# VectorE's bit patterns and one operand of each small LayerNorm step moved to PSUM

### What is the reference?

```python
def fake_quant(x, scale, zp):
    q = clip(round(x / scale + zp), 0, 255)
    return (q - zp) * scale

# layernorm(x) = (x - mean) / sqrt(var + 1e-5), over the last axis
x = x + tanh(g_xattn) * matmul(fake_quant(layernorm(x)), fake_quant(ctx))      # LN1
n = layernorm(x)                                                               # LN2
w_l = dequant_kbit(qweight, lut4, 4)   # bitplanes: 32 weights' bit p in one int32 word; lut of 16 levels per row
w_h = dequant_kbit(qweight, lut8, 8)
mask = norm(n, axis=-1) > 64
x = x + tanh(g_ffn) * (where(mask, n @ w_h.T, n @ w_l.T) + bias)
# x: (2, 1024, 2048) f32, ctx: (2, 2048, 2048) f32, weights 2048 x 2048
```

### What was edited?

The eight bit patterns lie in PSUM behind the masks (`bit_of`); bit 0 is taken by one operation that shifts the words and ANDs them with the first pattern, read from PSUM, instead of with a constant. Of each small step of LN1 and LN2 one operand or the result lies in PSUM (`lnp`, `mv1`, `moments`), the other in SBUF. The root's refinement multiplies in another order, and LN2's variance is taken as offset squared less the mean square, for each tile of the pair alone, so that two steps fewer depend on one another.

```diff
--- before.py
+++ after.py
@@ -149,7 +149,7 @@
         der = sb("der", [P, 12], F32)
         RS1, RS2, TX, TF, ALPHA, C1, C2, CC1, CC2, SS, TFN = range(11)
         flag = sb("flag", [P, 1], I32)
-        byte_bits = sb("byte_bits", [P, 8], I32)
+        byte_bits = sb("byte_bits", [P, 1], I32)
         ident = sb("ident", [P, P], F16)
         ident32 = sb("ident32", [P, P], F32)
         ones = sb("ones", [P, NC], F16)
@@ -160,10 +160,11 @@
 
         sums = sb("sums", [P, 2, NT, CH], F32)
         unread = sb("unread", [P, NC], F16)
-        moments = sb("moments", [P, 2, NT], F32)
-        shift = sb("shift", [P, 2, NT], F32)
-        mv = sb("mv", [P, 2, NT, 2], F32)
+        shift = sb("shift", [P, NT], F32)
+        mv2 = sb("mv2", [P, NT, 2], F32)
         ln = sb("ln", [P, 4, NT], F32)
+        EPS_VAR, ROOT, HALF, GAIN = range(4)
+        INV, ERR, RSTD, MEAN_R, OFF, NEG_VAR = range(6)
         lq = sb("lq", [P, 2, NT], F32)
         lnx = sb("lnx", [P, 2, NT], F32)
         lut = sb("lut", [P, OT, LEVELS], F32)
@@ -179,6 +180,11 @@
         mk = pb("mk", [P, 1024], I32)
         mk_words = mk[:, 0:768].rearrange("p (b s w) -> p b s w", b=3, s=4)
         mk_bytes = mk[:, 0:768].bitcast(U8).rearrange("p (b n) -> p b n", b=3)
+
+        bit_of = mk[:, 768:776]
+        lnp = mk[:, 784:784 + 6 * NT].bitcast(F32).rearrange("p (a t) -> p a t", a=6)
+        mv1 = mk[:, 816:816 + 2 * NT].bitcast(F32).rearrange("p (t m) -> p t m", m=2)
+        moments = mk[:, 832:832 + 2 * NT].bitcast(F32).rearrange("p (m t) -> p m t", m=2)
 
         par_in, lut_in, bias_in = sem("par_in"), sem("lut_in"), sem("bias_in")
         qw_in = [sem(f"qw_in{g}") for g in range(2)]
@@ -430,7 +436,7 @@
                     if c or t:
 
                         act.wait_ge(x1_squared, NT * c + t)
-                    A.activation(unread[:, :], xs[:, t, c * NC:(c + 1) * NC], ACT.Square, bias=shift[:, 0, t:t + 1],
+                    A.activation(unread[:, :], xs[:, t, c * NC:(c + 1) * NC], ACT.Square, bias=shift[:, t:t + 1],
                                  accum_out=sums[:, 1, t, c:c + 1]).then_inc(x1_squared, 1)
 
             def w_copy(n, halves=range(2)):
@@ -576,8 +582,9 @@
 
 
             dve.wait_ge(bits_set, 1)
-            for n in range(1, 8):
-                step(V.tensor_scalar(byte_bits[:, n:n + 1], byte_bits[:, 0:1], n, None, ALU.logical_shift_left))
+            for n in range(8):
+                a = step(V.tensor_scalar(bit_of[:, n:n + 1], byte_bits[:, 0:1], n, None, ALU.logical_shift_left))
+            after(a)
 
             dve.wait_ge(par_in, 16)
             step(V.reciprocal(col(RS1), par[:, S1:S1 + 1]))
@@ -623,8 +630,9 @@
                     n = 4 * (g - 1) - 1
                     dve.wait_ge(pool_leaf_made, pool_made(n, pool_leaves(n)[-1]))
                     dve.wait_ge(act_leaf_made, act_made(n, act_leaves(n)[-1]))
+                low = bit_of[:, 0:1].rearrange("p (t w) -> p t w", t=1).broadcast_to([P, 2, WORDS])
                 for s in range(8):
-                    i = V.tensor_scalar(b0[:, g % 2, :, s], qw[:, g % 2, :, 0], s, BITS, ALU.logical_shift_right, ALU.bitwise_and)
+                    i = V.scalar_tensor_tensor(b0[:, g % 2, :, s], qw[:, g % 2, :, 0], s, low, ALU.logical_shift_right, ALU.bitwise_and)
                     if s < 7:
                         step(i)
                     else:
@@ -636,7 +644,7 @@
                 if n:
                     dve.wait_ge(selected, SELECTS * n)
                 words = qw[:, (o // 2) % 2, o % 2:o % 2 + 1, 1:4].rearrange("p a b w -> p b a w").broadcast_to([P, 3, 4, WORDS])
-                bits = byte_bits[:, 4 * h:4 * h + 4].rearrange("p (a s c) -> p a s c", a=1, c=1).broadcast_to([P, 3, 4, WORDS])
+                bits = bit_of[:, 4 * h:4 * h + 4].rearrange("p (a s c) -> p a s c", a=1, c=1).broadcast_to([P, 3, 4, WORDS])
                 V.tensor_tensor(mk_words[:, :, :, :], words, bits, ALU.bitwise_and).then_inc(masks_made, 1)
                 dve.wait_ge(masks_made, n + 1)
                 yield
@@ -690,27 +698,27 @@
                 for j in range(4):
                     a = step(V.bn_stats(st1[:, t, j], xs[:, t, j * NC:(j + 1) * NC]))
                 after(a)
-                step(V.bn_aggr(mv[:, 0, t], st1[:, t].rearrange("p a n -> p (a n)")))
-
-            def normal(w, n, t, between=lambda: None):
-
-                after(own.n)
-                V.tensor_scalar(ln[:, 0, t], mv[:, w, t, 1], EPS, None, ALU.add).then_inc(var_ready, 1)
+                step(V.bn_aggr(mv1[:, t], st1[:, t].rearrange("p a n -> p (a n)")))
+
+            def root_of(n, t, between=lambda: None):
+
                 between()
                 dve.wait_ge(root_ready, n)
-                after(step(V.reciprocal(ln[:, 2, t], ln[:, 1, t])))
-                after(step(V.tensor_tensor(ln[:, 3, t], ln[:, 2, t], ln[:, 2, t], ALU.mult)))
-                after(step(V.tensor_tensor(ln[:, 3, t], ln[:, 3, t], ln[:, 0, t], ALU.mult)))
-                after(step(V.tensor_scalar(ln[:, 3, t], ln[:, 3, t], -0.5, 1.5, ALU.mult, ALU.add)))
-                after(step(V.tensor_tensor(ln[:, 3, t], ln[:, 3, t], ln[:, 2, t], ALU.mult)))
+                after(step(V.reciprocal(lnp[:, INV, t], ln[:, ROOT, t])))
+                after(step(V.tensor_tensor(ln[:, HALF, t], ln[:, EPS_VAR, t], lnp[:, INV, t], ALU.mult)))
+                after(step(V.tensor_tensor(lnp[:, ERR, t], ln[:, HALF, t], lnp[:, INV, t], ALU.mult)))
+                after(step(V.tensor_scalar(ln[:, GAIN, t], lnp[:, ERR, t], -0.5, 1.5, ALU.mult, ALU.add)))
+                after(step(V.tensor_tensor(lnp[:, RSTD, t], ln[:, GAIN, t], lnp[:, INV, t], ALU.mult)))
 
             def normal_q1(n, t):
                 after(own.n)
-                V.tensor_scalar(shift[:, 0, t], mv[:, 0, t, 0], -1.0, None, ALU.mult).then_inc(shift_ready, 1)
-                normal(0, n, t)
-                after(step(V.tensor_scalar(lq[:, 0, t], ln[:, 3, t], col(RS1), None, ALU.mult)))
-                after(step(V.tensor_tensor(ln[:, 2, t], mv[:, 0, t, 0], lq[:, 0, t], ALU.mult)))
-                V.tensor_scalar(lq[:, 1, t], ln[:, 2, t], -1.0, par[:, Z1:Z1 + 1], ALU.mult, ALU.add).then_inc(ln_ready, 1)
+                V.tensor_scalar(ln[:, EPS_VAR, t], mv1[:, t, 1], EPS, None, ALU.add).then_inc(var_ready, 1)
+                V.tensor_scalar(shift[:, t], mv1[:, t, 0], -1.0, None, ALU.mult).then_inc(shift_ready, 1)
+                dve.wait_ge(shift_ready, n)
+                root_of(n, t)
+                step(V.tensor_scalar(lq[:, 0, t], lnp[:, RSTD, t], col(RS1), None, ALU.mult))
+                after(step(V.tensor_tensor(lnp[:, MEAN_R, t], shift[:, t], lnp[:, RSTD, t], ALU.mult)))
+                V.tensor_scalar(lq[:, 1, t], lnp[:, MEAN_R, t], col(RS1), par[:, Z1:Z1 + 1], ALU.mult, ALU.add).then_inc(ln_ready, 1)
 
             def q1_clip(n):
                 by = n not in ACT_SCALES
@@ -738,14 +746,18 @@
                 dve.wait_ge(x1_added, NT * (CH - 1) + pair[-1] + 1)
                 dve.wait_ge(x1_squared, NT * (CH - 1) + pair[-1] + 1)
                 after(step(V.tensor_reduce(moments[:, :, t], sums[:, :, t, :], AX.X, ALU.add)))
-                after(step(V.tensor_scalar(mv[:, 1, t, :].rearrange("p t m -> p m t"), moments[:, :, t], 1.0 / D, None, ALU.mult)))
-                after(step(V.tensor_tensor(shift[:, 1, t], mv[:, 1, t, 0], shift[:, 0, t], ALU.add)))
-                after(step(V.tensor_tensor(shift[:, 1, t], shift[:, 1, t], shift[:, 1, t], ALU.mult)))
-                step(V.tensor_tensor(mv[:, 1, t, 1], mv[:, 1, t, 1], shift[:, 1, t], ALU.subtract))
-                normal(1, n, t, between)
-                after(step(V.tensor_scalar(lnx[:, 0, t], ln[:, 3, t], NSCALE, None, ALU.mult)))
-                after(step(V.tensor_tensor(ln[:, 2, t], mv[:, 1, t, 0], lnx[:, 0, t], ALU.mult)))
-                V.tensor_scalar(lnx[:, 1, t], ln[:, 2, t], -1.0, None, ALU.mult).then_inc(ln_ready, 1)
+                step(V.tensor_scalar(mv2[:, t, :].rearrange("p t m -> p m t"), moments[:, :, t], 1.0 / D, None, ALU.mult))
+                after(step(V.scalar_tensor_tensor(lnp[:, OFF, t], moments[:, 0, t], 1.0 / D, shift[:, t], ALU.mult, ALU.add)))
+                for m in pair:
+                    off = lnp[:, OFF, m:m + 1]
+                    a = step(V.scalar_tensor_tensor(lnp[:, NEG_VAR, m:m + 1], off, off, mv2[:, m, 1:2], ALU.mult, ALU.subtract))
+                after(a)
+                V.tensor_scalar(ln[:, EPS_VAR, t], lnp[:, NEG_VAR, t], -1.0, EPS, ALU.mult, ALU.add).then_inc(var_ready, 1)
+                dve.wait_ge(var_ready, n)
+                root_of(n, t, between)
+                step(V.tensor_scalar(lnx[:, 0, t], lnp[:, RSTD, t], NSCALE, None, ALU.mult))
+                after(step(V.tensor_tensor(lnp[:, MEAN_R, t], mv2[:, t, 0], lnp[:, RSTD, t], ALU.mult)))
+                V.tensor_scalar(lnx[:, 1, t], lnp[:, MEAN_R, t], -NSCALE, None, ALU.mult).then_inc(ln_ready, 1)
 
             def n_low(t, u):
```

### Where does the old version spend its time?

How to read it: one execution, slowest core, us unless ns; L and a number is a source line. 1 busy time by engine, 2 the same in 40 slices (tenths; PEclk the granted TensorE clock), 3 DMA queues, 4 the chain that set the end, 5 groups by cost and what they waited for, 6 DMA issues and landing times.

```text
span 263.0 us, 3075 instructions; the slowest of 8 cores (254.8 to 263.0 us)
## 1 busy us (share of the span) xinstructions
PE 192.6 (73%) x1056; PEld 102.4 (39%) x1056; DVE 232.2 (88%) x328; ACT 171.6 (65%) x189; POOL 192.2 (73%) x145
## 2 busy tenths in 40 slices
PE   0005279599779599944769992997995698988694
PEld 0005234235234334533654632553551453543351
DVE  4589699639999979899999999999999999999951
ACT  2315989649969953388896569579644774929430
POOL 2769689576987997057737568999919999899700
PEclk9999999959999979985598997799999799999799
DMA  4999968999990100000000001010100101001111
GB/s 76 311 324 327 290 198 214 294 327 325 298 311 1 42 5 2 4 0 0 0 2 0 2 0 40 0 44 0 41 2 0 40 0 40 2 0 40 40 42 40
DMA packets 13510, 24.50 MB, mean 93 GB/s; under 512 B 2736, under 2 KB 3760, under 8 KB 12976
## 3 DMA queue, kind: packets, MB, share of 16 engines
q1 hardware_dynamic: 13488, 24.19, 29.7%
HBM read 22.09 MB, written 2.10 MB: 92 GB/s over the span
## 4 chain that ended last, share of the span: by engine, by line
DVE 42%; PE 28%; issue 15%; POOL 6%; DMA 4%; ACT 3%; SPq 1%; DVEq 0%; ACTq 0%
DVE leaf L661 24%; PE acc L898 21%; DMA xs<-x 4%; DVE b L627 3%; DVE mk L640 3%; POOL leaf L309 3%; DVE area L754 3%; DVE st L691 3%; POOL w_hl L302 2%; PE acc L916 2%; POOL area L326 1%; PE acc L918 1%; PE acc L917 1%; PE tp L843 1%; ACT unread L433 1%
## 5 line engine op out<-in xcount | busy, mean ns | idle before, releaser
L661 DVE COPY_PREDICATED leaf<-mk,leaf 128x1024 f32<-128x1024 uint8 (+1 forms) x119 | 142.6, 1240 | 2.2 <-issue 0.3
L309 POOL TENSOR_SCALAR leaf<-b,lutd,lut 128x1024 f32<-128x1024 uint8 x91 | 117.8, 1304 | 28.8 <-DVE leaf L661 21.4
L898 PE MATMUL acc<-area,q_area 128*128 128x512 f16 x256 | 63.2, 412 | 10.6 <-issue 9.4
L399 ACT ACTIVATE leaf<-b,lut,lutd 128x1024 f32<-128x1024 uint8 x37 | 43.7, 1236 | 12.7 <-DVE leaf L661 8.1
L302 POOL TENSOR_TENSOR w_hl<-leaf,w_hl 128x1024 f16<-128x1024 f32 (+1 forms) x17 | 33.7, 1984 | 16.3 <-ACT w_hl L450 16.3
L898 PEld LDWEIGHTS acc<-area,q_area 128*128 128x128 f16 x256 | 26.3, 105 | 46.0 <-issue 20.0
L424 ACT ACTIVATE area<-area,par,der 128x2048 uint8<-128x2048 f32 (+1 forms) x16 | 32.7, 2084 | 5.6 <-PE acc L898 2.9
L450 ACT ACTIVATE w_hl<-leaf 128x1024 f16<-128x1024 f32 (+1 forms) x18 | 17.1, 958 | 22.6 <-DVE leaf L661 22.6
L843 PE MATMUL tp<-ident,w_hl 128*128 128x128 f16 x256 | 20.1, 239 | 15.5 <-POOL w_hl L302 15.5
L828 PE MATMUL acc<-ident,area 128*128 128x128 f16 x64 | 7.5, 311 | 27.9 <-DVE area L718 27.9
L916 PE MATMUL acc<-area 128*128 128x512 f16 x64 | 25.2, 394 | 2.7 <-ACT area L441 2.3
(11 more groups left out here) (88 smaller groups left out, 231.9 us busy)
## 6 DMA issues: line engine op xcount, KB each, us to landing
area<-ctx SPq DMA_DIRECT2D x16, 1024.0 KB, 10.3
xs<-x SPq DMA_DIRECT2D x4, 1024.0 KB, 12.2
out<-q_area SPq DMA_DIRECT2D x8, 256.0 KB, 2.0
qw<-planes SPq DMA_DIRECT2D x4, 256.0 KB, 4.8
lut<-lut SPq DMA_DIRECT2D x1, 64.0 KB, 3.9
par<-par SPq DMA_DIRECT2D x1, 3.0 KB, 3.0
bia<-bias SPq DMA_DIRECT2D x1, 4.0 KB, 14.7
```

Source lines behind the costliest of these rows:

```text
L309: G.tensor_scalar(leaf[:, i], b0_bytes(n), lutd[:, n // 2, i:i + 1], lut[:, n // 2, 2 * i:2 * i + 1], ALU.mult, ALU.add).then_inc(pool_lea ...
L399: A.activation(first_leaf(n) if i == 0 else leaf[:, i], b0_bytes(n), ACT.Identity, bias=lut[:, n // 2, 2 * i:2 * i + 1], scale=lutd[:, n / ...
L661: V.copy_predicated(L[dst][:, part], mk_bytes[:, bit - 1, part], L[src][:, part]).then_inc(selected, 1)
L898: last = T.matmul(acc[:, t], q1T[:, t, k], q2[:, c % 2, k], start=k == 0, stop=k == KT - 1)
```

### What were the times without the change?

| what | value |
|---|---|
| median of 3 runs | 266.65 us (265.38 to 268.31) |
| profiled execution | 264.83 us, span 263.0 us on the slowest core |
| busy: VectorE (DVE) | 232.2 us (88%) |
| busy: TensorE (PE) | 192.6 us (73%) |
| busy: GpSimd (POOL) | 192.2 us (73%) |
| busy: ScalarE (ACT) | 171.6 us (65%) |
| chain that ended last | DVE 42%, PE 28%, issue 15%, POOL 6% |
| predicated copies (L661) | 142.6 us, 119 instructions, mean 1240 ns |
| mask step (L640), 128x768 | 18.1 us, 16 instructions, mean 1133 ns, median 966 ns |
| bit 0 (L627), 128x128 | 14.4 us, 32 instructions, mean 521 ns |
| adding a chunk to x (L727), 128x512 with an operand in PSUM | 11.6 us, 16 instructions, mean 743 ns |
| LN2's low part (L754), 128x512 f16 from PSUM and SBUF | two in a row at 119.50 us, between LN2's steps: 1.27 us |
| GpSimd's leaves (L309), 128x1024 | 117.8 us, 91 instructions, mean 1304 ns |

### Did it help?

Faster: a run takes 3.5% less time than it did.

The changed kernel takes 256.22 us (median of 10 runs, 255.04 to 259.34) against 265.7 us in the same ten rounds: a ratio of 0.965, 95% interval 0.961 to 0.9689. That is 9.5 us less; 5.6 us less were forecast.

A forecast was written before the change was run, and what follows sets the result against it. VectorE was taken to bind from 139 us, TensorE before 103 us. LN 3.2 us plus bit 0 3.2 us made 6.4 us, less 0.8 us for costs: 261.0 us forecast, between 257.5 and 265.0.

The forecast's parts named there:

- the new bit 0 step: Shift-and-AND of two tensors taking bit 0: estimated at 0.31 us for 128 columns, 2.4 us for eight.
- the end: Stretch behind VectorE's selections, from 232 us, where the chain runs through GpSimd and TensorE; no saving was named there.
- LN2, 3.2 us: Second LN's second pair: four steps of 0.90 to 1.05 us fall to 0.16 us each, saving 3.2 us.
- the shorter chain: Fewer dependent steps in the second LN: brings little, as VectorE instructions stay 14 per pair; no size given.
- Bit 0, 3.2 us: Two bit 0 groups behind 139 us: 1.6 us saved in each, 3.2 us together.
- PSUM's price, 0.8 us taken off: PSUM reads may slow the 16 mask steps and small steps, and GpSimd may not follow wholly: 0.8 us off.
- The rival that went the other way: Mask step at 1.4 us adds 4.3 us behind 139 us; bit 0 nothing, LN half: near 269.5 us; slower overall 0.05.
- What was not seen: the mask step: 16 mask steps, 0.97 us at the median: no gain named, only a possible small cost from PSUM reads.
- the bit 0 group near 66 us: Bit 0 group before 103 us: hidden under TensorE, whose first-product matmuls bind there; nothing expected.

### Why the prediction had the direction right and the size wrong

**What bounds.** The prediction said that VectorE sets the pace from 139 us on, and that its small LN steps and the steps taking bit 0 wait for GpSimd's running instruction where both tensors lie in SBUF. This was right and is the main cause of the outcome. (GpSimd's free share in that stretch, read as 14%, is 16%: it is busy for 39.42 of 47 us.) With only the LN operands put back in SBUF the kernel took 259.45 us, with only bit 0's pattern put back 260.33 us, with only the mask step's put back 260.04 us, against 256.22 us with all in PSUM; with all put back and the new arithmetic kept it took 264.7 us, near the 265.63 us of before. What failed is the sum: the new bit 0 step was priced too high (2.4 us for eight, measured 1.66), 0.8 us was taken off for costs that did not come, and the end was put at nothing (measured 1.1). On the slowest cores of the two traced executions the parts are 3.5 us for LN2's second pair, 0.5 us between the pairs, 4.7 us for the bit 0 groups, 1.1 us at the end and 0.7 us ahead of LN2; they come to 10.5 us, where the medians differ by 9.5.

The Trainium skill states the rule in "SBUF — State Buffer", section "Who interferes with whom": a VectorE instruction with two SBUF inputs contends with a GpSimd instruction that reads SBUF, the later one waits until the other is done, and with at most one SBUF input, outside the two-port modes, there is no contention. The trace agrees: the first product of the root's refinement took 0.90 us with both tensors in SBUF and 0.16 us with one in PSUM.

**LN2, 3.2 us.** Nearly right: in the mean of the cores the stretch from the second pair's reduction to the last low part fell from 20.24 to 16.66 us, 3.6 us, of which 3.4 came back when the operands alone went back to SBUF (20.08 us). That the shorter chain brings little was a slight miss: it took 0.5 to 0.7 us off the stretch between the two pairs' reductions, with the operands in either place.

**Bit 0, 3.2 us: the term that was sized most wrongly.** The prediction priced the new step at 0.31 us and eight of them at 2.4 us, as if they ran one after another. They record 0.28 us each but start 0.2 us apart, and a group takes 1.66 us; that is all of the error in this term. The same shows in the kernel before: eight of the old steps took 1.17 us where nothing held them up, less than the 1.7 us (eight times 0.211) that the prediction took for the least. On the slowest core the two groups fell from 3.97 and 4.04 us to 1.67 and 1.65, 4.7 us instead of 3.2. On other cores the old groups took 1.2 to 4.1 us, and the mean saving of the eight was 2.6 us, less than forecast. The metric counts the slowest core, which in this execution had both at 4; with the old step put back into the changed kernel every core had both at 3.9 to 4.0, and the kernel took 260.43 us, 4.2 more.

**PSUM's price, 0.8 us taken off.** There was none: the mask step's median went from 0.966 to 0.961 us, and the small LN steps stay near 0.16 us. The rival that went the other way, a mask step of 1.4 us, did not come about.

**What was not seen: the mask step.** The forecast gave it no gain, since its median showed no wait, and behind 139 us none of them did wait in the kernel before. Its share is real because the waits pass on: with bit 0 freed and the mask pattern in SBUF, the mask step behind it took 2.75 us instead of 0.96. Group and mask step together then took 4.3 us, where the slowest core before took 4.8 and 4.9, so bit 0 in PSUM without the mask pattern keeps some 0.5 us of its 2.3 us per group. Putting the LN's, bit 0's or the mask step's operands back costs 3.2, 4.1 and 3.8 us, 11.1 us together, where all of them brought 9.5; each of these is uncertain by 2 us or more, so that the parts overlap is shown by the group and its mask step, not by this sum.

**The end, 1.1 us not forecast.** In the kernel before, TensorE's granted clock fell to half, 1.2 GHz, for 3.4 us behind the last mask step on all eight cores; after, it stayed until TensorE's last matmul on all. Stretches of the trace, columns length, busy us of TensorE, its weight loads, VectorE, ScalarE and GpSimd, then the clock and DMA; first the kernel before, then after:

```profile
242.00:246.20 4.20, 1.80 (x14) 0.78 (x13) 4.13 (x6) 2.14 (x5) 4.20 (x4) 1.00 0.00 0
246.20:250.00 3.80, 3.80 (x16) 1.88 (x17) 3.70 (x7) 2.11 (x3) 2.33 (x2) 0.55 0.18 69
```

```profile
233.00:237.00 4.00, 2.29 (x16) 1.03 (x14) 3.83 (x6) 2.57 (x5) 3.10 (x4) 1.00 0.00 0
237.00:241.00 4.00, 3.82 (x28) 2.00 (x29) 3.92 (x6) 2.17 (x3) 2.40 (x3) 1.00 0.17 66
```

TensorE had stood still for 1.9 and 0.5 us just ahead of its fall. In the kernel after it stood still for 1.3 and 0.5 us on five cores and for 1.9 and 0.5 us on three, and the clock stayed on all of them. With the mask pattern in SBUF the clock fell on all eight cores again, and from the last mask step to VectorE's end they took 18.6 to 18.9 us instead of 17.4 to 17.6. With bit 0's constant put back it fell on four, which took 18.0 to 18.15 us, while the other four took 17.45; with bit 0's pattern in SBUF it fell on six, which took 17.7 to 18.0 us, while the other two took 17.6 to 17.7; with the LN operands put back it fell on one, which took 18.0 us, the others 17.4 to 17.6. The lost time goes with the fallen clock; why it falls in one kernel and not in the other stays open.

GpSimd held up by the last mask step is not enough to explain it. Its leaf beside that step took 1.9 to 2.0 us instead of 1.2, so its next subtraction began 2.0 us after the step's start. On five cores of the changed kernel that subtraction began as late, 2.0 to 2.2 us, there behind ScalarE, and with the clock up they still took 17.5 to 17.6 us. The longest times, 18.4 to 18.9 us, came where GpSimd was held up and the clock fell.

**Ahead of LN2, nothing expected.** The prediction had the bit 0 group near 66 us hidden under TensorE. From its start to LN2's first reduction the cores took 1.1 us less in the mean, and 0.4 us more in the stretch ahead of it. On the slowest core of before that group and the mask step behind it took 7.8 us, and the addition of a chunk to x came behind them without any idle time. After, they took 2.5 us and VectorE waited 4.19 us for TensorE there, so that the addition began only 0.9 us earlier:

```profile
65.97 5.18 DVE L627 TENSOR_SCALAR b<-qw 128x128 int32<-128x128 int32 x8
71.06 2.68 DVE L640 TENSOR_TENSOR mk<-qw,byte_bits 128x768 int32<-128x768 int32 x1
73.78 2.50 DVE L661 COPY_PREDICATED leaf<-mk,leaf 128x1024 f32<-128x1024 uint8 x2
76.19 0.73 DVE L727 SCALAR_TENSOR_TENSOR xs<-acc,der,xs 128x512 f32<-128x512 f32 x1
```

```profile
65.99 1.66 DVE L635 SCALAR_TENSOR_TENSOR b<-qw,mk 128x128 int32<-128x128 int32 x8
67.56 0.96 DVE L648 TENSOR_TENSOR mk<-qw,mk 128x768 int32<-128x768 int32 x1
68.55 2.51 DVE L669 COPY_PREDICATED leaf<-mk,leaf 128x1024 f32<-128x1024 uint8 x2
75.25 0.75 DVE L735 SCALAR_TENSOR_TENSOR xs<-acc,der,xs 128x512 f32<-128x512 f32 x1 [4.19 <-PE acc L910]
```

The 1.1 us is not shown to come from this group. With the constant put back, or bit 0's pattern put back in SBUF, there are four cores whose clock did not fall in this stretch: the group near 66 us took 5.1 to 5.6 us on them again, and the whole stretch 37.1 to 37.3 us. That is no more than on seven such cores of the changed kernel (36.5 to 37.5 us), and less than on the six such cores of before (37.4 to 38.2 us). So these cores bear out that the group is hidden, and the cause of the 1.1 us stays open. Where the clock fell within the stretch before or after, the slowest core of either kernel among them, it took 39.0 to 39.7 us.

### What carries over to other kernels?

Where VectorE sets the pace beside a busy GpSimd, look for short steps with durations many times their shortest; here they waited, and one operand in PSUM freed them at no price seen. Free all such steps in a row, since the wait goes on to the next that still needs what GpSimd holds: a step that shows no wait may only stand behind one that took it. Price a run of short steps by the spacing of their starts, and take the waits of the core that sets the metric beside their mean: one traced execution can have them by chance.

### What did the runs show of the hardware?

- The operation matters less than the place: eight shift-and-ANDs of 128x128 behind the same copies took 3.97 us with a constant and 4.46 us with a second tensor in SBUF, and 1.66 us with that tensor in PSUM. Undisturbed, the form with the constant is the quickest, 1.17 us at the start of the kernel.
- One-tensor steps wait too: adding epsilon to 128x2 values, SBUF to SBUF, took 1.00 us beside GpSimd's leaves, and 0.16 us from PSUM. The Trainium skill, "VectorE: DVE Perf Modes", section "Why PSUM operands drop a tier", has the fast two-port mode need both SBUF read ports, so an operand in PSUM keeps a step out of it; the two durations agree with that.
- Whichever began first held up the other. On core 0 of before a bit 0 group began as one of GpSimd's leaves ended, and took 1.18 us; the next leaf, begun 0.2 us into it, took 2.88 us beside the group and the mask step behind it:

```profile
141.15 1.18 DVE L627 TENSOR_SCALAR b<-qw 128x128 int32<-128x128 int32 x8
```

```profile
141.38 2.88 POOL L309 TENSOR_SCALAR leaf<-b,lutd,lut 128x1024 f32<-128x1024 uint8 x1 [0.21 <-DVE leaf L661]
```

- So GpSimd is held up as well. Its leaf beside the last mask step took 1.9 to 2.0 us on all 24 cores of the three kernels traced with the mask pattern in SBUF, and 1.2 us on all 32 of the four with it in PSUM. Its five leaves beside an earlier mask step took 6.97 us and 6.18 us; before, then after:

```profile
163.27 6.97 POOL L309 TENSOR_SCALAR leaf<-b,lutd,lut 128x1024 f32<-128x1024 uint8 x5 [0.88 <-DVE leaf L661]
```

```profile
156.45 6.18 POOL L315 TENSOR_SCALAR leaf<-b,lutd,lut 128x1024 f32<-128x1024 uint8 x5 [1.68 <-DVE leaf L669]
```

- The predicated copies, with their mask in PSUM, showed no such waits: 1309 ns before and 1312 ns after, in the mean of 105.
